# Second attention: place of ScalarE's copy of four heads' outputs, and order of buffer fills and word stores

## The diff under test

Two steps move in the lists of two engines; no instruction is added or taken away. ScalarE has the copy `ps_y` to `yq` ahead of `keep_max` and of the first two exponentials of its slot, where it stood behind them. SyncE has the two fills ahead of the two spreads, where they stood behind them; since the fills' steps are 19 and 23 and the spreads' 11 and 15, and a front has eight slots, a fill and a spread of the next front fall into the same slot.

```diff
@@ SyncE
                 for n in SLOTS_ALL:
                     if turned(n) is not None:
                         shifts(turned(n))
+                    if front_at(n, 19) is not None:
+                        fill(2 * front_at(n, 19))
+                    if front_at(n, 23) is not None:
+                        fill(2 * front_at(n, 23) + 1)
                     if front_at(n, 11) is not None:
                         spread(front_at(n, 11), 0)
                     if front_at(n, 15) is not None:
                         spread(front_at(n, 15), 1)
-                    if front_at(n, 19) is not None:
-                        fill(2 * front_at(n, 19))
-                    if front_at(n, 23) is not None:
-                        fill(2 * front_at(n, 23) + 1)
@@ ScalarE
                 for n in SLOTS_ALL:
-                    if turned(n) is not None:
-                        keep_max(turned(n))
-                    if BACK <= n < NHEADS + BACK:
-                        exps(n - BACK, (0, 1))
                     if n >= 12 and n % QUAD == 2 and (n - 14) // QUAD < NQUADS:
                         u = (n - 14) // QUAD
                         act.wait_ge(s_y, u + 1)
                         if u >= 1:
                             act.wait_ge(s_yt, u)
                             act.wait_ge(s_sum, u)
                         act.activation(yq[:], ps_y[:], ACT.Copy).then_inc(s_yc, 1)
+                    if turned(n) is not None:
+                        keep_max(turned(n))
+                    if BACK <= n < NHEADS + BACK:
+                        exps(n - BACK, (0, 1))
```

## The computation

```python
xh = x.reshape(b, t, H, HD).transpose(0, 2, 1, 3)
q_c = (xh @ W_DQ.T) @ W_UQ.T;      q_n = rms_norm(q_c, q_norm_w)
q = concat([q_n, q_n @ W_QR.T])
kv = (xh @ W_DKV.T) @ W_UKV.T;     k_c, v_c = kv[..., :HD], kv[..., HD:]
k = concat([rms_norm(k_c, k_norm_w), xh @ W_KR.T])
scores = einsum('bhqd,bhkd->bhqk', q, k) * HD ** -0.5
ctx = einsum('bhqk,bhkd->bhqd', softmax(scores + causal), v_c)
x = layernorm(x + (ctx @ W_O.T).transpose(0, 2, 1, 3).reshape(b, t, d))
```

## The kernel as it stood

| what | value |
|---|---|
| median of 3 runs | 1809.42 us (1807.58 to 1809.5) |
| profiled execution, its own time | 1814.03 us |
| profiled execution, span | 1812.3 us |
| PE busy | 1611.6 us, 89% |
| DVE busy | 1202.1 us, 66% |
| ACT busy | 1021.6 us, 56% |
| from 1300 to 1400 us: PE, DVE, ACT busy | 85.37, 82.97, 68.07 us |
| from 1300 to 1400 us: granted clock, DMA share | 0.99, 0.80 |

### Its profile

The page is one execution under the profiler, slowest core; times in us unless marked ns, Lnnn a source line. Parts: engine busy times, 40 slices in busy tenths (PEclk is TensorE's granted clock), DMA queues, the critical chain, the costliest instruction groups (busy, mean ns, idle before and its releaser), DMA issues. The chain is left out here.

```text
span 1812.3 us, 30068 instructions
## 1 busy us (share of the span) xinstructions
PE 1611.6 (89%) x9060; PEld 1115.0 (62%) x9061; DVE 1202.1 (66%) x4134; ACT 1021.6 (56%) x2544; POOL 454.7 (25%) x843
## 2 busy tenths in 40 slices
PE   6899999999999999978688875888888888899996
PEld 4667676767676767654577643655555554466665
DVE  1797878787878888827444455678778677234245
ACT  1676767676767676624233363566667666652430
POOL 1000101010101010101444275556666453200001
PEclk9999999999999999989799987899999999999998
DMA  5211111111111111120244427677887678000000
GB/s 107 72 30 47 41 47 42 48 42 47 40 48 36 49 40 36 36 93 1 85 134 135 111 76 144 120 135 129 136 130 125 117 118 137 1 7 18 18 24 30
DMA packets 82623, 128.35 MB, mean 71 GB/s; under 512 B 14640, under 2 KB 40704, under 8 KB 82352
## 3 DMA queue, kind: packets, MB, share of 16 engines
q1 hardware_dynamic: 71232, 100.11, 26.6%
q0 software_dynamic: 9664, 25.93, 6.4%
q10 hardware_dynamic: 1584, 0.55, 0.2%
HBM read 73.59 MB, written 35.65 MB: 60 GB/s over the span
## 5 line engine op out<-in xcount | busy, mean ns | idle before, releaser
L416 ACT ACTIVATE c_probs<-c_probs,a_negmax 128x128 f32<-128x128 f32 (+3 forms) x512 | 279.7, 550 | 0.0
L2030 DVE CUSTOM_DVE_ANT_0 a_junk<-a_ps_score,c_mask 128x128 f32<-128x128 f32 (+3 forms) x512 | 220.3, 486 | 54.5 <-PE a_ps_score L1660 48.5
L421 ACT ACTIVATE c_probs<-a_ps_trans 128x512 f32<-128x512 f32 (+1 forms) x256 | 124.7, 487 | 215.1 <-PE a_ps_trans L334 214.2
L1880 ACT ACTIVATE c_probs<-a_ps_st 128x384 f32<-128x384 f32 (+1 forms) x384 | 188.7, 525 | 91.9 <-PE a_ps_st L1682 89.2
L476 DVE CUSTOM_DVE_ANT_0 c_probs<-a_ps_score,c_mask 128x128 f32<-128x128 f32 (+3 forms) x512 | 219.7, 485 | 20.2 <-PE a_ps_score L318 19.2
L334 PE MATMUL a_ps_trans<-c_ident,c_probs 128*128 128x128 f32 x1280 | 188.8, 278 | 17.7 <-DVE c_probs L493 16.0
L334 PEld LDWEIGHTS a_ps_trans<-c_ident,c_probs 128*128 128x128 f32 x1280 | 147.6, 142 | 87.1 <-issue 39.3
L1682 PE MATMUL a_ps_st<-a_qs,a_ks 128*128 128x512 f32 (+3 forms) x512 | 148.4, 363 | 46.5 <-ACT c_probs L1880 35.2
L539 POOL TENSOR_SCALAR a_rstd<-a_mv 128x4 f32<-128x4 f32 x8 | 1.8, 230 | 705.8 <-DVE a_mv L506 705.8
L317 PE MATMUL a_ps_score<-a_kh,a_qs 128*128 128x128 f32 (+3 forms) x512 | 167.5, 351 | 7.7 <-issue 5.2
L493 DVE TENSOR_SCALAR c_probs<-c_probs,a_recip 128x128 f32<-128x128 f32 (+3 forms) x512 | 164.3, 385 | 4.5
(11 more groups left out here) (274 smaller groups left out, 3151.1 us busy)
## 6 DMA issues: line engine op xcount, KB each, us to landing
a_qs<-a_qlow SPq DMA_DIRECT2D x128, 128.0 KB, 2.2
bounce<-a_words SPq DMA_DIRECT2D x64, 256.0 KB, 2.1
a_qs<-bounce SPq DMA_DIRECT2D x128, 128.0 KB, 5.7
a_ks<-bounce SPq DMA_DIRECT2D x128, 128.0 KB, 6.2
slot_out<-m_y SPq DMA_DIRECT2D x80, 128.0 KB, 1.7
a_xT<-in_xT SPq DMA_DIRECT2D x8, 512.0 KB
c_X<-in_x SPq DMA_DIRECT2D x8, 512.0 KB
token_rows<-c_X SPq DMA_DIRECT2D x8, 512.0 KB, 5.7
```

Of the source, the lines that this page charges most:

```text
L416: act.activation(at, at, ACT.Exp, scale=-1.0, bias=negmax[:, n % 4, i:i + 1], accum_out=rowsum[:, n % 4, i:i + 1]).then_inc(s_exp, 1)
L421: act.activation(probT[:, n % 4, TGCOL[grp]:TGCOL[grp] + TGLEN[grp]], ps_trans[(3 * n + grp) % 2][:, 0:TGLEN[grp]], ACT.Copy).then_inc(s_p ...
L1880: act.activation(probT[:, r8, col:col + width], ps_st[item % 2][:, 0:width], ACT.Exp).then_inc(s_stc, 1)
L2030: dve.tensor_tensor_reduce(out=junk[:, to:to + keys], in0=ps_score[g][:, at:at + keys], in1=C.mask[:, L - keys:L], scale=-1.0, scalar=3.0e ...
```

## On the chip

The kernel now needs 1.1% less time.

The changed kernel takes 1790.72 us (median of 5 runs, 1783.78 to 1793.5) against 1809.42 us before (median of 5, 1804.67 to 1811.66). The ratio is 0.9891, with a 95% interval of 0.9864 to 0.9919: 1.1% faster, 18.7 us by the medians. The profiled execution spans 1783.9 us, against 1812.3 us.

The account below looks back on a forecast made before the run. It took TensorE as the busiest engine (85.37 of 100 us), VectorE right behind; the copy's wait of 24.4 us goes, 8.4 us return, so 1809.4 - 16 = 1793.4, about 1794 us, range 1785 to 1808.

Parts of the forecast that it names:

- The main cause: Second attention, TensorE: the transpose of a quad's outputs waits for ScalarE's copy; with the copy first, this wait can go.
- The copy's 24.4 us: TensorE's wait before the transpose of outputs, 18 waits over 32 quads; all 24.4 us can go.
- a third was to come back: Second attention: of the 24.4 us, 8.4 us return as TensorE's waits for the shift, the exponentials or VectorE.
- the sum: Whole kernel: 24.4 - 8.4 = 16 us gained, 1809.4 - 16 = 1793.4, about 1794 us.
- The shift: SyncE's queue: its DMA lands 8.28 us after issue because fills stand ahead; TensorE already waits 9.2 us for it.
- the fills would start earlier: SyncE's queue: no longer behind a store waiting for VectorE, fills start about 1 to 3 us earlier.
- The way to the other side: Stores right ahead of the shift delay its landing some 1 us in each of 32 quads: 1815 us; slower given 0.09.

## Review

### Why the prediction was right, and what it had not seen

**The main cause.** The prediction gave the gain to one wait: TensorE stands still ahead of the transpose of four heads' outputs ("a quad") until ScalarE has copied them. That wait went, from 25.1 us in 19 waits to 0.7 us in one. But this pays only together with the other half of the change, in SyncE's queue the fills (the DMAs that load the next quads into their head buffers) ahead of the stores of projected words. With the copy moved ahead alone the kernel took 1805.43 us against 1805.98 us before; with the fills moved ahead alone 1806.2 us; with both it gained 1.1%. With the copy ahead and, of the two fills, only that of a front's first quad ahead of the query words' store it took 1790.96 us, within the noise the whole gain. What joins the halves is TensorE's clock. Between the first and the last transpose ("the long stretch") the copy alone left 23.8 us of full speed withheld, and TensorE was busy 382.1 us; with the one fill ahead of its store as well, 5.2 us (0.02 x 104.1 + 0.03 x 104.2), and it was busy 367.1 us, at about the same idle time (50.6 and 49.5 us). Over all runs of the two kernels the mean granted clock is 0.963 and 0.970, which is 13.1 of the 14.5 us between them.

**The copy's 24.4 us, of which a third was to come back.** The prediction let the whole wait of 24.4 us go and 8.4 us come back as waits for the shift (the row maxima that a DMA puts into the head buffer), for ScalarE's exponentials or for VectorE (a third is 8.1 us; the sum took 8.4). Of the 16 us forecast, 13.5 us came in the long stretch. Taking the withheld full speed off each long stretch (an upper bound for what the clock cost, since idle time loses nothing) leaves 416.8 us before and 420.7 us with the fills alone, but 404.7 to 411.4 us in the five kernels with the copy first, and 414.3 us with the copy between the exponentials. So the copy's place is worth some 5 to 12 us at equal clock, half of its wait or less. The rest came back mainly in one of the three places named, VectorE: TensorE's scores wait for its maxima. Only 2.1 us of it shows as idle time (none before). The larger part is busy time: the same 452 score matmuls are busy 105.0 us for 97.1 us before, and 105 to 108 us in every kernel with the copy first, against 97 to 98 us in those without. The waits for the exponentials did not grow (35.2 to 34.6 us), nor those for the shift (9.2 to 9.3 us; in the long stretch 4.9 to 6.5 us).

**What the sum left out.** Two terms were missing. The first is the start of the stage, 5.1 us: the first fill stood behind the word stores of a front (eight heads' projections) that was not computed yet. With SyncE's old order at the start alone the kernel took 1795.2 us, and these 5 us were gone again. The second is the clock: the prediction treated it as given, and it decided whether there was any gain. With the copy alone the shift's waits rose by 5.4 us (9.2 to 14.6 us), so by the prediction's terms much of the 24.4 us had to be left as a gain; there was none. The time came out near because the missing start made up for what the copy gave less, and because the change had the fills' half in it; that the sum was close is partly luck.

**The shift.** It was said that its DMA is slow because fills stand ahead of it in the queue. That step is wrong: issued on ScalarE's queue, with nothing ahead of it, the shift still landed in 6.6 us. It is slow while the fills' bytes are moving, in either queue; with no fill left, at the end of the stage, it landed in 1.8 us. That the fills would start earlier since they no longer stand behind a store that waits for VectorE was the useful half of the reasoning: the two stores of the query words held the queue for 3.53 us with the copy alone, and freeing the one fill behind them carries the whole effect. What it changed is not the mean wait but which quads wait: with the copy alone every second shift took 7.3 to 8.4 us to land and those between 2.2 to 4.9 us; in the changed kernel, over the same part of the stage, all took 4.7 to 6.9 us.

**The way to the other side**, stores ahead of the shift that let it land 1 us later, did not come: its landing went from 6.6 to 5.7 us at the median.

**What stays open.** That the clock costs the gain with the copy alone is shown by busy time and granted clock. What brings it down is not shown. In that run it fell behind all seven waits for the shift up to 1400 us that lie in slots (turns of one head) in which TensorE has only scores to do and no projections (four score matmuls in 1.48 us instead of 0.85 us right behind waits of 0.17, 0.94 and 0.57 us), and the changed kernel has no such wait there and no such fall. But with the shift on ScalarE's queue the clock fell behind only four of seven waits of the same kind, and in the kernel before behind one of three. No run took the wait in that place away and left the rest alone; the one that was meant to, on ScalarE's queue, kept its waits. So the shift's wait in just those slots is a likely cause and not a proven one. The other four of the eleven falls came after one later wait of 1.89 us for the shift and three of 2.17 us for the exponentials; in the changed kernel one of three such waits for the exponentials was followed by a fall, and with the one fill ahead none of three. The places of the falls are those of one profiled execution for each kernel. Why the fills alone did not shorten the long stretch is not explained beyond 3 us more of waits in all for the shift (8.1 us against 4.9 us within the stretch).

### What to carry to other kernels

When a change takes many short waits away from a matmul engine that is 85% busy, test its halves apart and read busy time and granted clock beside the waits: here about the same idle time came with 367 or 382 us of busy time, and half of the change alone looked worthless. Look at a transfer's time one by one and not only at its median. In an in-order issue queue, put transfers whose inputs are ready ahead of one that waits for another engine, above all at the start of a stage, where the step behind it holds up everything. And a small urgent transfer isn't made fast by a queue of its own while large ones are moving; start the large ones earlier.

### What the runs showed of the hardware that was not expected

With the copy moved ahead alone, the granted clock of TensorE fell to its lower level (0.52 over 6.2 us) in a stretch in which the engine was 89% busy (96.65 of 108.20 us), right behind waits of 0.17, 0.94 and 0.57 us, while a single wait of 1.68 us for the exponentials, at 1231.60 us of the same run, was followed by matmuls at full speed (24 in 1.50 us). An 8 KB transfer took 6.6 us at the median beside fills of 128 KB each, on SyncE's queue behind them and on ScalarE's queue alike, and 1.8 us at best, among others in the last two quads, when no fill was left. The same median hid a swing between 2.2 and 8.4 us from one quad to the next.
